# Two attention layers, a recycled attention and a gated MLP: VectorE takes the low part of a group's summed values two steps behind ScalarE's high part instead of one

## What was changed

VectorE issues `dve_lo` of a group in the step after next behind ScalarE's `act_hi`, where it issued it in the next one. Its place inside the step stays: behind the step's maximum, reciprocal and copy of turned weights, and ahead of the residual's addition, RoPE and the lookup's terms. No instruction, wait or buffer is added or removed.

```diff
@@ -1496,7 +1496,7 @@
                 u = fl.unit_at(step - fl.LAG)
                 if u is not None and not fl.by_act(u):
                     fl.take_turned(dve, u)
-                g = fl.group_at(step - 1)
+                g = fl.group_at(step - 2)
                 if g is not None:
                     if g == KT:
 
```

## What the kernel has to compute

```python
scores = jnp.einsum('bhqd,bhkd->bhqk', Qf, Kf) * scale
scores = jnp.where(causal[None, None], scores, jnp.finfo(scores.dtype).min)
attn = jax.nn.softmax(scores, axis=-1)
out = jnp.einsum('bhts,bhsd->bhtd', attn, V)
y = out.transpose(0, 2, 1, 3).reshape(Bx, Tx, C)
return y @ Wp
...
x = x + ga * _L0_attn_ref(h, ...)
h = _layernorm(x, axis=-1) * (1 + cb) + sb
x = x + gb * _L0_ffn_ref(h, ...)
```

## Where the time went without the edit

| | |
|---|---|
| median of 3 runs | 2536.68 us (2536.16 to 2537.17) |
| profiled execution: time, span | 2538.1 us, 2536.1 us |
| TensorE busy, granted clock | 95% of the span, 0.978 |
| VectorE busy | 69% |
| ScalarE busy | 48% |
| GpSimd busy | 33% |
| chain that ended last | 71% TensorE, 17% VectorE, 5% issue, 3% DMA, 2% ScalarE |

### Its profile

How to read it: one execution, slowest core, us unless ns; L and a number is a source line. 1 busy time by engine, 2 the same in 40 slices (tenths; PEclk the granted TensorE clock), 3 DMA queues, 4 the chain that set the end, 5 groups by cost and what they waited for, 6 DMA issues and landing times.

```text
span 2536.1 us, 43160 instructions
## 1 busy us (share of the span) xinstructions
PE 2406.8 (95%) x13984; PEld 1629.8 (64%) x13984; DVE 1754.9 (69%) x4221; ACT 1212.6 (48%) x3463; POOL 843.4 (33%) x1251
## 2 busy tenths in 40 slices
PE   5889999999999999987899999999999999999996
PEld 3556666666666666654666666566666666788885
DVE  5677888887787778879377877868787877312222
ACT  2355444544444544445356657675666656211111
POOL 2333344444444434432144444443333434000000
PEclk9899999999999999998999999999999998999998
DMA  9234221222232212222222122322212242701101
GB/s 346 95 109 110 101 75 68 93 76 101 84 109 84 101 63 73 80 92 79 100 97 101 51 81 93 117 68 80 101 41 91 70 172 81 278 34 71 38 17 38
DMA packets 101613, 238.34 MB, mean 94 GB/s; under 512 B 19688, under 2 KB 23784, under 8 KB 96784
## 3 DMA queue, kind: packets, MB, share of 16 engines
q1 hardware_dynamic: 101392, 235.60, 26.2%
HBM read 155.28 MB, written 80.30 MB: 93 GB/s over the span
## 4 chain that ended last, share of the span: by engine, by line
PE 71%; DVE 17%; issue 5%; DMA 3%; ACT 2%; POOL 1%; SPq 0%; DVEq 0%; ACTq 0%; POOLq 0%
PE bank L1655 32%; PE bank L233 13%; PE bank L249 8%; PE bank L272 8%; PE bank L665 5%; DVE lay_lut_w L648 4%; PE bank L237 3%; DVE lay_nmax L287 3%; DVE lay_pt L319 2%; DMA h_work<-lay_hh 2%; DVE lay_eq L631 1%; ACT lay_w L334 1%; PE bank L477 1%; PE bank L1704 1%; DVE lay_x L385 1%
## 5 line engine op out<-in xcount | busy, mean ns | idle before, releaser
L347 POOL TENSOR_SCALAR lay_w<-lay_w,lay_rs 128x128 f32<-128x128 f32 (+3 forms) x1024 | 680.9, 674 | 1235.5 <-DVE lay_rs L300 1235.2
L334 ACT ACTIVATE lay_w<-bank,lay_nmax 128x128 f32<-128x128 f32 (+3 forms) x1024 | 542.7, 530 | 802.2 <-DVE lay_nmax L287 782.4
L287 DVE TENSOR_REDUCE lay_nmax<-bank 128x1 f32<-128x128 f32 (+3 forms) x1024 | 493.2, 483 | 296.4 <-PE bank L237 292.5
L249 PE MATMUL bank<-all_ident,lay_w 128*128 128x128 f32 x2560 | 458.9, 279 | 24.1 <-DVE lay_pt L319 11.3
L648 DVE SCALAR_TENSOR_TENSOR lay_lut_w<-lay_eq,lay_lut,lay_lut_w 128x528 f32<-128x528 bf16 x480 | 406.7, 847 | 1.7
L249 PEld LDWEIGHTS bank<-all_ident,lay_w 128*128 128x128 f32 x2560 | 305.3, 143 | 76.5 <-issue 35.0
L317 ACT ACTIVATE lay_pt<-bank 128x128 f32<-128x128 f32 (+3 forms) x768 | 320.9, 418 | 64.9 <-PE bank L249 64.7
L233 PE MATMUL bank<-lay_kt,lay_qt 64*128 64x128 f32 (+3 forms) x1024 | 261.1, 491 | 22.9 <-ACT lay_w L334 21.8
L233 PE MATMUL bank<-lay_m_kt,lay_m_qt 32*128 32x256 f32 (+3 forms) x1024 | 252.0, 483 | 11.1 <-ACT lay_w L334 10.2
L1655 PE MATMUL bank<-lay_f_h,lay_f_w 128*128 128x512 f32 (+1 forms) x1056 | 256.0, 395 | 0.0
L1655 PEld LDWEIGHTS bank<-lay_f_h,lay_f_w 128*128 128x128 f32 (+1 forms) x1056 | 196.0, 187 | 43.6 <-issue 0.6
(11 more groups left out here) (157 smaller groups left out, 2998.0 us busy)
## 6 DMA issues: line engine op xcount, KB each, us to landing
h_work<-lay_hh SPq DMA_DIRECT2D x60, 512.0 KB, 3.0
lay_h<-h_work SPq DMA_DIRECT2D x15, 2048.0 KB, 8.0
x_work<-lay_x SPq DMA_DIRECT2D x24, 1024.0 KB, 4.7
lay_x<-x_work SPq DMA_DIRECT2D x24, 1024.0 KB, 5.9
w_work<-lay_lut_w SPq DMA_DIRECT2D x32, 528.0 KB, 3.1
lay_f_w<-w_work SPq DMA_DIRECT2D x11, 1536.0 KB, 11.8
lay_m_h<-h_work SPq DMA_DIRECT2D x8, 2048.0 KB, 8.0
lay_lut_w<-in_idx_dram SPq DMA_DIRECT2D x32, 264.0 KB, 2.8
```

The lines of the kernel that those rows point to most:

```text
L249: mm = pe.transpose(self.bank[self.TURNED[u % len(self.TURNED)]][:, to * P:(to + 1) * P], self.w[:, u % self.WR, m * P:(m + 1) * P], self. ...
L287: dve.tensor_reduce(self.nmax[:, u % self.SMALL:u % self.SMALL + 1], self.scores(u)[:, 0:n * P], AX, ALU.max, negate=True).then_inc(self.s ...
L334: act.activation(self.w[:, u % self.WR, 0:n * P], self.scores(u)[:, 0:n * P], ACT.Exp, bias=self.nmax[:, k:k + 1], accum_out=self.sums[:, ...
L347: pool.tensor_scalar(w, w, self.rs[:, k:k + 1], 1.0, ALU.mult, ALU.mult).then_inc(self.s_norm, 1)
```

## Timing with the edit

Change in run time: -0.29%.

The changed kernel took 2529.62 us (median of 20 runs, 2523.91 to 2535.01), against 2536.38 us of the kernel before (20 runs, 2531.03 to 2541.59): a ratio of 0.9971 (95% interval 0.9965 to 0.9977), 6.8 us less. The profiled execution took 2529.65 us, with a span of 2527.6 us and a granted clock of 0.975.

What follows compares the result with a forecast made beforehand. The prediction took TensorE, busy 95% of the span, to bound the kernel. Its sum was 2536.7 - 6 + 4 = 2534.7, given as 2535 us, range 2526 to 2544.

Steps and rivals of the forecast that it cites:

- the likeliest outcome: Whole kernel: time within 0.2% of the kernel before, chance 0.43; faster by over 0.2% had 0.32, slower 0.25.
- 6 us of gain: Grouped attention: half of TensorE's 11.3 us of waits (15, one per iteration) for VectorE's copies of turned weights goes.
- 4 us of cost: Later attentions: TensorE waits for the later low part before the norm's transposes and the output product's fourth piece, 4 us.
- Rival that didn't come: Later attentions: both early readers stall, swallowing the first stage's gain, about 2547 us; slower by over 0.2% had chance 0.25.

## Review

### Why the prediction was right in its direction and wrong in its reasons

**The time and the range.** 2535 us was predicted, in 2526 to 2544; it came out at 2529.62. The direction of the sum was right, but the likeliest outcome (within 0.2%) was not the one that came: 6.8 us is 0.27 to 0.29%, where a gain of 2 us had been summed up, 6 us of gain less 4 us of cost. That the range held is owed to its 18 us of width: the gain came from another place, and the cost did not show in the time.

**The main cause.** By the medians, more than half of the gain comes from three of the 96 moved subtractions (a group's low part, on VectorE). With only those three issued one step later the kernel was 4.2 us faster (ratio 0.9983, 0.9974 to 0.9992); with the other 93 moved instead it was 0.8 us faster (0.9996, 0.9987 to 1.0005). At these three places, in iterations 0, 1 and 14 of the grouped attention, the group's low part stood in VectorE's queue just ahead of a layer norm's split and waited 3.0 us for ScalarE. The norm's pieces pass one after another through a single buffer (high part, split, store, next high part), and the next exponential stands behind the next high part; so VectorE's wait went straight into the chain that feeds TensorE. In iteration 1 the split began 1.93 us after its input was ready (199.05 against 197.12) and begins with it now, and from one high part to the next it takes 4.56 us instead of 6.44. The Trainium skill, TensorE: Matmul & The Clock Gate, section "Architectural detail: the array is 16× 32×32, not 1× 128×128", says that ScalarE and VectorE are "strict FIFO"; this trace agrees, as the split's 1.93 us behind a waiting low part show.

**Step that failed: half of TensorE's waits for copies of turned weights, 6 us, taken as the gain.** VectorE's waits for ScalarE's high part were read as alike, about 1.1 us each, by dividing 65.4 us by 60, and the copies were taken as their only way to TensorE. They were 0.48 or 1.14 us in most groups, 3.0 in three and 9.64 in the last, and the three held most of the gain, by way of the norm's chain, which the prediction did not have. The longest one held little: it is among the 93 that together gave 0.8 us, and the stretch of the trace that holds it became 1.5 us shorter. The copies' waits did shrink, from 11.3 to 7.9 us (to 9.8 with all but the three moved); in the twelve iterations without a norm's chain they fell from 8.7 to 6.2 us in that kernel, and these iterations are 2.2 us shorter (818.62 against 820.83 us), about 0.18 us each: right in kind and a third of the size. Even this is mostly lost elsewhere: TensorE waits 6.0 us instead of 4.8 for VectorE's rotation of the next queries, and near two of these waits the granted clock fell to half, in both kernels with these groups moved and in none of the four others; the 16 steps around the one took 2.7 us longer or more (42.55 and 43.87 us against 39.77 to 39.83), the 12 around the other 1.1 us.

**Step that failed: 4 us of cost in the later attentions.** It was forecast that TensorE would wait for the later low part before the norm's transposes and before the output product. It does: 15.4 us in 15 waits, where it waited 1.0 us before, nearly four times what was taken. But it costs nothing that can be measured: with only the groups of the later attentions moved the kernel took 2535.39 us against 2535.85 (0.9998, 0.9989 to 1.0007). The maximum goes ahead of the low part there, so the exponential is done earlier (in one traced pair 0.71 us behind the one before it instead of 2.49), and pairs of score matmuls that had been held apart overlap again: 252.0 us of busy time became 236.8 at the same mean duration, which is 15.2 us, and their visible waits fell by 4.9 us (11.1 to 6.2). The sum counted what the new order makes TensorE wait for and not what it lets go sooner. The Trainium skill, TensorEngine Tiling (Array Packing), section "Overview", describes the array as independent tiles for small matrices; the trace agrees, with four matmuls of 533 ns mean in 0.91 us. The balance is not even: at full clock an iteration of the first later attention took 0.7 us longer (108.7 against 108.0) and one of the second 1.1 us less (111.6 to 111.7 against 112.7 to 112.8), and one iteration of the second lost 3.2 us (114.8 to 114.9) to 10.2 us of half clock in each of the three kernels with these groups moved.

**Rival that didn't come.** 2547 us was named for the case that both early readers of the low part (the norm's transposes and the output product) stall in all eight iterations by 0.6 to 1.3 us. They stalled in 15 of 16 places, mostly by 0.25 us in the first later attention and by 1.48 us in the second, and the kernel was faster nonetheless.

**What stays open.** The two halves, 4.2 us with the three subtractions moved and 0.8 us with the other 93, sum to 5.0 of the 6.8 us. The intervals of each (about 2.3 us to either side) cover the rest, so whether the halves help each other isn't shown. The stretches of half clock that stand only in the kernels with more groups moved are read from one trace of each; that the longer waits brought them isn't shown. That the norm's single buffer makes the place dear wasn't tried with a second buffer.

### What to carry to other kernels

In an in-order queue an instruction is priced by what stands behind it: look for the subtraction, copy or split that waits for another engine just ahead of a link of a serial chain (here one buffer between two engines and a store), and list its waits one by one, as a mean of 1.1 us hid three of 3.0 us. The length alone doesn't price them: the one of 9.64 us, at the end of a stage, was worth little. When an order changes, count both sides of it: which reader now waits, and whose input now comes sooner; of 15.4 us of TensorE's waits for the low part nothing could be found in the time. Where matmuls of two heads share the array, compare a group's busy time with its count times its mean: busy time that falls at the same mean (252.0 to 236.8 us here) is a wait that the matmuls' own rows don't show; the rows of their weight loads do (52.2 to 34.0 us).

### What the runs showed of the hardware that had not been expected

Two executions of the same code can part by 4 us in the first 160 us. The kernel with only the later groups moved is the kernel before up to 1290 us, yet its exponential of unit 32 starts at 153.2 us against 157.2. The granted clock differed on the way; TensorE and the others from 134 to 160 us, before and then that kernel (window: length, busy of each engine with counts, PEclk, DMA share, GB/s):

```profile
134.00:160.00 26.00, 23.10 (x134) 13.52 (x131) 18.36 (x41) 14.32 (x45) 7.71 (x12) 0.90 0.28 103
```

```profile
134.00:160.00 26.00, 22.70 (x152) 14.77 (x152) 22.20 (x51) 15.57 (x48) 8.51 (x14) 1.00 0.26 104
```

0.90 is a mean of stretches at full clock (2.4 GHz) and at half (1.2 GHz); 1.00 is full throughout. Here the offset doesn't come from the code, so a profile of each kernel can't be subtracted from its start: only stretches at full clock, between two marks inside one profile, repeat (820.83, 820.96, 820.91 and 821.14 us for the twelve iterations in the four kernels whose code is the same there).

Some stretches of half clock do go with the code. In the middle iterations of the second later attention it fell only in the kernels with the later groups moved: at 1831.9 and 1889.9 us with only those moved, at 1836.7 and 1894.7 with all but the three, and at 1940.0 and 1998.0 with the whole change, for 6.8 and 3.4 us each time. Each of the six falls came within 0.15 us of the end of a wait of TensorE of 1.48 us for the low part. Most waits of that length were not followed by one.
